# Second attention of a fused two-layer block: scores made twice, heads stacked by DMA, values held stationary

## What was changed

The queries and keys of a head are stacked by DMA from 128 rows into 48 rows (high, high, low against high, low, high), so that one f16 product per head makes the scores; six buffers hold the stacks. The scores are made twice: once with queries in the rows, for the maxima, and once turned, with keys in the rows. For the second time the negated maxima, split in two f16 parts, are transposed, copied and sent by DMA into two further rows of the queries' stack, against two rows of a constant in the keys' stack; ScalarE then exponentiates a bank of four heads at once with no bias. The weights are not transposed and not split: the values are the stationary operand (32 columns, f32), four heads side by side in the columns of the array, and the output, which comes out turned, is copied and transposed back. The split of the values in the first attention and the masking of the keys are gone. A product of 256 columns that nothing reads stands ahead of each group of scores; those between the products with the values are gone. The host gives the keys a second time in an order by row within the head.

The diff, cut: of the functions that it replaces only the new lines are shown, since the old ones are printed above.

```diff
@@ -84,6 +84,8 @@
...
     SCALE1 = float(DH) ** -0.5
+    HW, GROUP, STACKS = 32, 4, 6
+    SHARE = 1024.0
...
@@ -148,12 +150,12 @@
...
         bdqs = sb("bdqs", [P, P])
-        parity = sb("parity", [P, 2])
...
         wk1_s = sb("wk1_s", [DH, P])
-        v1h = sb("v1h", [P, T, NH, DH + 1], f16)
-        v1l = sb("v1l", [P, T, NH, DH + 1], f16)
+        VW = DH + 1
+        v1_flat = sb("v1", [P, T * NH * VW + HW - VW])
+        v1 = v1_flat[:, 0:T * NH * VW].rearrange("p (t h e) -> p t h e", h=NH, e=VW)
...
@@ -215,15 +217,17 @@
...
         k1s = take([2, DC, P])
...
         khl = [take([2, DC, P], f16) for _ in range(2)]
...
+        qhl = [take([2, DC, P], f16) for _ in range(2)]
+        kst = [take([NH, P], f16) for _ in range(STACKS)]
+        qst = [take([NH, P], f16) for _ in range(STACKS)]
+        nmh = [take([2, NH], f16) for _ in range(2)]
+        mT = [take([P], f16) for _ in range(2)]
+        pT = take([2, GROUP * P])
+        oT = take([2, GROUP * P])
         o1 = take([2, NH, DH])
...
+        one_rows = take([P], f16)
+        nm1 = take([2, NH])
...
@@ -424,9 +430,28 @@
             def load_keys(k):
...
+                at_least(sp, c_kl, k.t - 1)
                 sp.dma_start(k1s[:, k.p, :, :],
...
+                             keysT[k.t, :, :].rearrange("p (c s) -> p c s", c=DC)).then_inc(c_kin[k.p], 16)
+            def stack(rows, part):
+                return rows[part * DH:(part + 1) * DH, :, :]
+            def keys_stacked(k):
+                at_least(sp, c_st, (k.t + 1 - STACKS) * GROUP)
+                sp.wait_ge(c_kh, k.t + 1)
+                for part in (0, 2):
+                    sp.dma_start(stack(kst[k.t % STACKS], part), khl[k.p][:, 0, :, :]).then_inc(c_kst[k.p], 16)
+                sp.wait_ge(c_kl, k.t + 1)
+                sp.dma_start(stack(kst[k.t % STACKS], 1), khl[k.p][:, 1, :, :]).then_inc(c_kst[k.p], 16)
+            def queries_stacked(k):
+                at_least(sp, c_st, (k.t + 1 - STACKS) * GROUP)
+                sp.wait_ge(c_qc, k.t + 1)
+                for part in (0, 1):
+                    sp.dma_start(stack(qst[k.t % STACKS], part), qhl[k.p][:, 0, :, :]).then_inc(c_qst[k.p], 16)
+                sp.wait_ge(c_ql, k.t + 1)
+                sp.dma_start(stack(qst[k.t % STACKS], 2), qhl[k.p][:, 1, :, :]).then_inc(c_qst[k.p], 16)
...
@@ -440,9 +465,15 @@
...
                                  ).then_inc(back_in[n][j], 16)
-            with sp.Fori(1, T // 2) as i:
-                for p in range(2):
-                    load_keys(Tile(2 * i + p, p, i))
+            sp.wait_ge(const_ready, 3)
+            for t in range(STACKS):
+                sp.dma_start(kst[t][3 * DH:3 * DH + 2, :, :], one_rows[0:2 * NH, :]).then_inc(c_kst[t % 2], 16)
+            def later_loads(k):
+                if k.t > 1:
+                    load_keys(k)
+            steps(sp, T, [(6, keys_stacked), (8, later_loads), (5, queries_stacked)], peel=T)
             def store(b):
...
@@ -573,32 +604,14 @@
             def keys(k):
                 pool.wait_ge(c_kin[k.p], (k.half + 1) * 16)
...
+                if k.half > 0:
+                    pool.wait_ge(c_kst[k.p], kst_from[k.p] + k.half * 48)
...
                                         ALU.subtract).then_inc(c_kl, 1)
...
             def add(k):
...
@@ -649,7 +663,7 @@
...
-            steps(pool, T, [(2, values), (0, add), (4, c_power), (3, later_keys)], peel=T)
+            steps(pool, T, [(6, c_power), (6, later_keys), (0, add)], peel=T)
...
@@ -727,7 +741,7 @@
             def attend(k):
                 pe.wait_ge(a_ptc, k.t + 1)
-                pe.wait_ge(a_vl, k.t + 1)
+                pe.wait_ge(a_vc, k.t + 1)
...
@@ -860,75 +874,73 @@
             def c_transposes(k):
                 pe.wait_ge(c_xn, k.t + 1)
...
+                at_least(pe, c_ql, k.t)
                 for c in range(DC):
...
+                    last = nc.tensor.transpose(bank(0)[:, c * P:(c + 1) * P],
...
             def c_project(k):
                 pe.wait_ge(c_trc, k.t + 1)
...
+                mm(bank(0)[:, 0:D], bdqs[:, :], xT[:, 0, 0:D], start=True, stop=True).then_inc(c_q, 1)
+            def c_scores(g):
                 def step(k):
...
+                    if g == 0:
+                        pe.wait_ge(c_qst[k.p], qst_from[k.p] + (k.half + 1) * 48)
+                        pe.wait_ge(c_kst[k.p], kst_from[k.p] + (k.half + 1) * 48)
+                    at_least(pe, c_sm, k.t * GROUP + g - 1)
+                    idle_products(1, bank(4 + g % 2)[:, 0:256], gate_row[:, 0:256])
+                    for j in range(GROUP):
+                        n = g * GROUP + j
+                        last = mm(bank(4 + g % 2)[:, j * P:(j + 1) * P], qst[k.t % STACKS][0:3 * DH, n, :],
+                                  kst[k.t % STACKS][0:3 * DH, n, :], start=True, stop=True)
+                    last.then_inc(c_s, 1)
...
+            def c_maxima_turned(k):
+                pe.wait_ge(c_m, k.t + 1)
+                at_least(pe, c_mc, k.t)
+                nc.tensor.transpose(bank(1).bitcast(f16)[0:2 * NH, 0:P],
+                                    nmh[k.p].rearrange("p n h -> p (n h)"), ident_h[:, :]).then_inc(c_mt, 1)
+            def c_scores_turned(g):
                 def step(k):
...
+                    if g == 0:
+                        pe.wait_ge(c_mst[k.p], mst_from[k.p] + (k.half + 1) * 16)
+                    at_least(pe, c_e, k.t * GROUP + g - 1)
+                    for j in range(GROUP):
+                        n = g * GROUP + j
+                        last = mm(bank(6 + g % 2)[:, j * P:(j + 1) * P], kst[k.t % STACKS][0:3 * DH + 2, n, :],
+                                  qst[k.t % STACKS][0:3 * DH + 2, n, :], start=True, stop=True)
+                    last.then_inc(c_st, 1)
...
+            def c_values(g):
                 def step(k):
...
+                    if g == 0:
+                        at_least(pe, c_f2, k.t - 1)
+                    pe.wait_ge(c_e, k.t * GROUP + g + 1)
+                    for j in range(GROUP):
+                        h = j % 2 * NBD + 2 * g + j // 2
+                        at = (k.t * NH + h) * VW
+                        last = mm(bank(2 + k.p)[j * HW:(j + 1) * HW, g * P:(g + 1) * P], v1_flat[:, at:at + HW],
+                                  pT[:, g % 2, j * P:(j + 1) * P], start=True, stop=True)
...
+            def c_turned_back(k):
+                pe.wait_ge(c_oc, k.t + 1)
+                for g in range(GROUP):
+                    last = nc.tensor.transpose(bank(2 + k.p)[:, g * P:(g + 1) * P],
+                                               oT[:, k.p, g * P:(g + 1) * P], ident[:, :])
+                last.then_inc(c_ot, 1)
             pe.wait_ge(st_done, 1)
...
+            steps(pe, T, [(1, c_scores_turned(0)), (3, c_scores(0)), (2, c_maxima_turned), (1, c_scores_turned(1)),
+                          (3, c_scores(1)), (0, c_turned_back), (5, c_transposes), (1, c_values(0)),
+                          (1, c_scores_turned(2)), (3, c_scores(2)), (1, c_values(1)), (5, c_project),
+                          (1, c_scores_turned(3)), (3, c_scores(3)), (1, c_values(2)), (1, c_values(3))], peel=T)
             def d_transposes(k):
@@ -1021,7 +1033,7 @@
             def v_copy(k):
...
                 act.copy(v0[:, k.p, :], bank(4 + k.p)[:, 0:D])
-                act.copy(v1h[:, k.t, :, 0:DH],
+                act.copy(v1[:, k.t, :, 0:DH],
...
             def exps(k):
@@ -1133,38 +1145,38 @@
             def c_xcopy(k):
                 act.wait_ge(c_tr, k.t + 1)
...
+                act.copy(xT[:, 0, 0:D], bank(0)[:, 0:D]).then_inc(c_trc, 1)
             def c_qcopy(k):
                 act.wait_ge(c_q, k.t + 1)
...
+                if k.half > 0:
+                    act.wait_ge(c_qst[k.p], qst_from[k.p] + k.half * 48)
+                act.copy(qhl[k.p][:, 0, :, :], bank(0)[:, 0:D].rearrange("p (c s) -> p c s", c=DC)
+                         ).then_inc(c_qc, 1)
+            def c_exp(g):
                 def step(k):
...
+                    act.wait_ge(c_st, k.t * GROUP + (g + 1))
+                    at_least(act, c_v, k.t * GROUP + (g - 1))
+                    act.activation(pT[:, g % 2, :], bank(6 + g % 2), ACT.Exp).then_inc(c_e, 1)
...
+            def c_maxima_copy(k):
+                act.wait_ge(c_mt, k.t + 1)
+                if k.half > 0:
+                    act.wait_ge(c_mst[k.p], mst_from[k.p] + k.half * 16)
+                act.copy(mT[k.p][0:2 * NH, :], bank(1).bitcast(f16)[0:2 * NH, 0:P]).then_inc(c_mc, 1)
+                act.wait_ge(c_mc, k.t + 1)
+                act.dma_start(qst[k.t % STACKS][3 * DH:3 * DH + 2, :, :], mT[k.p][0:2 * NH, :]
+                              ).then_inc(c_mst[k.p], 16)
+            def c_ocopy(k):
+                act.wait_ge(c_v, k.t * GROUP + GROUP)
+                at_least(act, c_ot, k.t - 1)
+                act.copy(oT[:, k.p, :], bank(2 + k.p)).then_inc(c_oc, 1)
```

(152 more changed lines are left out.)

14 lines of the change are left out of this document (removed).

## The computation

```python
x = x + attention0(layernorm(x), ctx, ctx)      # one head of 256, causal
x = x + experts(layernorm(x))                   # 8 experts, top 2
kh, qh, vh = heads(ctx) @ Wk.T, heads(layernorm(x)) @ Wq.T, heads(ctx) @ Wv.T
scores = einsum('bqhd,bkhd->bhqk', qh, kh) / sqrt(16)
x = x + einsum('bhqk,bkhd->bqhd', softmax(scores), vh)
x = x + quantised_ffn(layernorm(x))
```

## The kernel as it stood

| what | value |
| --- | --- |
| median of three runs | 533.67 us (533.62 to 535.82) |
| the profiled execution | 535.37 us, its span 533.7 us |
| busy share of the span | PE 83%, DVE 81%, ACT 58%, POOL 56% |
| second attention: first normalised tile, first output (L1557), last output (L1560) | 317.8, 338.2, 444.2 us from the start |
| stretch 400 to 420 us | of 20 us: DVE busy 19.29, ACT 18.62, PE 17.81, POOL 16.49; granted clock 1.00 |
| stretch 320 to 330 us | DVE busy 4.63 of 10 us, DMA share 0.96, granted clock 0.50 |
| stretch 20 to 60 us, first attention | of 40 us: DVE busy 34.22, PE 33.67, ACT 27.26 |
| f16 products of 128 columns with 128x128 weights (L802) | x1872, 112.5 us busy |

### One profiled run, no edit

The page is one execution under the profiler, slowest core; times in us unless marked ns, Lnnn a source line. Parts: engine busy times, 40 slices in busy tenths (PEclk is TensorE's granted clock), DMA queues, the critical chain, the costliest instruction groups (busy, mean ns, idle before and its releaser), DMA issues.

```text
span 533.7 us, 14026 instructions
## 1 busy us (share of the span) xinstructions
PE 443.6 (83%) x5010; PEld 352.1 (66%) x5010; DVE 432.7 (81%) x980; ACT 309.5 (58%) x774; POOL 296.2 (56%) x478
## 2 busy tenths in 40 slices
PE   4988877827999999999999858889888883887693
PEld 3877765513899999999989745777777762332251
DVE  1788886577699899998999545999999987889893
ACT  2666666625344543445536335999999996255660
POOL 6455578612476666776665377588888830000054
PEclk9999998977899999999999975999999995799998
DMA  8555561331121231112422199000000000000012
GB/s 280 202 200 185 193 229 62 104 50 61 32 70 60 65 118 60 60 59 64 120 62 57 59 193 155 12 14 17 20 20 20 10 2 1 0 0 0 2 55 102
DMA packets 31157, 41.05 MB, mean 77 GB/s; under 512 B 5552, under 2 KB 26320, under 8 KB 31120
## 3 DMA queue, kind: packets, MB, share of 16 engines
q1 hardware_dynamic: 23168, 26.83, 15.5%
q0 software_dynamic: 6912, 13.41, 10.3%
q10 hardware_dynamic: 1040, 0.38, 0.3%
HBM read 31.29 MB, written 9.32 MB: 76 GB/s over the span
## 4 chain that ended last, share of the span: by engine, by line
PE 36%; DVE 23%; ACT 14%; issue 12%; DMA 7%; POOL 5%; DVEq 1%; SPq 1%; ACTq 0%; POOLq 0%
PE ps L802 18%; PE ps L813 7%; ACT region_w L1147 5%; DMA region_r<-in_ctxT 3%; ACT region_w L1156 3%; DVE nm L1539 2%; DVE region_w L1643 2%; DVE region_w L1546 2%; PE ps L709 1%; DVE region_w L1321 1%; DVE region_w L1665 1%; PE ps L791 1%; DMA xs<-in_x 1%; ACT region_w L1140 1%; PE ps L678 1%
## 5 line engine op out<-in xcount | busy, mean ns | idle before, releaser
L802 PE MATMUL ps<-region_r,region_x 128*128 128x128 f16 x1872 | 112.5, 221 | 3.6 <-DVE region_x L1453 2.0
L802 PEld LDWEIGHTS ps<-region_r,region_x 128*128 128x128 f16 x1872 | 109.1, 99 | 5.5 <-issue 2.8
L1147 ACT ACTIVATE region_w<-ps,nm 128x128 f32<-128x128 f32 x256 | 77.2, 434 | 6.9 <-DVE nm L1539 6.9
L560 POOL DMA_INDIRECT planes<-region_r,dest_i x39 | 48.6, 1246 | 42.4 <-DVE region_r L1446 42.4
L1085 ACT ACTIVATE region_r<-ps 128x512 f32<-128x512 f32 x39 | 23.3, 598 | 75.7 <-PE ps L802 75.7
L813 PE MATMUL ps<-region_r 128*128 128x256 f16 x468 | 57.5, 273 | 1.9 <-DVE region_r L1440 1.9
L553 POOL DMA_INDIRECT xg_row<-rows_kept,source_i x39 | 39.8, 1020 | 33.6 <-DVE source_i L1412 17.6
L1546 DVE TENSOR_TENSOR region_w<-ps,region_w 128x512 f16<-128x512 f32 x64 | 43.9, 686 | 7.5 <-ACT region_w L1156 5.1
L813 PEld LDWEIGHTS ps<-region_r 128*128 128x128 f16 x468 | 44.1, 98 | 6.5 <-DVE region_r L1459 2.1
L1539 DVE TENSOR_REDUCE nm<-ps 128x4 f32<-128x512 f32 x64 | 43.5, 682 | 4.0 <-PE ps L884 4.0
L1156 ACT CAST region_w<-ps 128x512 f16<-128x512 f32 x64 | 42.6, 665 | 3.3 <-PE ps L894 3.2
(11 more groups left out here) (257 smaller groups left out, 1035.7 us busy)
## 6 DMA issues: line engine op xcount, KB each, us to landing
region_x<-in_experts SPq DMA_DIRECT2D x10, 768.0 KB, 4.4
stage<-in_experts SPq DMA_DIRECT2D x6, 768.0 KB, 4.4
xs<-in_x SPq DMA_DIRECT2D x4, 512.0 KB, 9.0
region_r<-in_ctxT SPq DMA_DIRECT2D x16, 128.0 KB, 4.3
rows_kept<-region_x SPq DMA_DIRECT2D x16, 128.0 KB, 2.3
region_w<-in_ctxT SPq DMA_DIRECT2D x16, 128.0 KB, 2.1
out_x<-region_r SPq DMA_DIRECT2D x16, 128.0 KB, 1.7
xs<-planes POOLq DMA_DIRECT2D x2, 768.0 KB, 10.2
```

The source lines that it names most:

```text
L560: pool.indirect_dma_start(out=planes[:, :], in_=y_out[:, n % 2, :], in_offset=None, out_offset=bass.IndirectOffsetOnAxis(ap=dest_i[:, n:n ...
L802: last = mm(bank(1 + 2 * k.p + n // HC)[:, n % HC * P:(n % HC + 1) * P], w[:, c, n * P:(n + 1) * P], xgT[:, k.p, (a + c) * P:(a + c + 1) * P],
L1147: last = act.activation(pr1[:, s % 2, j * P:(j + 1) * P], bank(4 + s)[:, j * P:(j + 1) * P], ACT.Exp, bias=nm1[:, s, j:j + 1])
```

## A guess before measuring

The prediction took VectorE to bound the second attention, at 7.1 us a tile. From 533.7 us it took 19 for shorter tiles, added 6 for the start and took 3.5 for the first attention: 517 us, between 507 and 530.

## On the chip

Run time went up by 11.1%.

The time rose from 533.93 us (median of 4 runs, 533.62 to 535.82) to 593.48 us (median of 4, 592.89 to 594.90). The ratio is 1.1111, with a 95% interval from 1.1078 to 1.1144: slower by 59.5 us. The profiled execution has a span of 591.2 us and a mean granted clock of 0.802, against 533.7 us and 0.932 before.

What follows compares the result with a forecast made beforehand.

Steps and rivals of the forecast that it cites:

- Half the clock: Second attention: TensorE, with gaps between short products, granted half its clock; 5.6 us of work become 9.5 or more; slower, chance 0.08.
- TensorE at 5 to 5.6 us a tile: Second attention: short f16 products, f32 products, transposes, projection and readerless products together take TensorE near 5 to 5.6 us.
- The 80 starts that priced the f32 products: L857 started 80 stationary-column products in 3.7 us, so 16 f32 products were put at 0.8 to 1.5 us a tile.
- VectorE down to 4.7 to 5.5 us a tile: Second attention: VectorE loses four 0.69 us subtractions, gains a 0.3 us split; 7.1 becomes 4.7, or up to 5.5.
- 5.8 us from tile to tile, 19 us back: Second attention: three engines near 5 to 5.6 us wait for each other, 5.8 a tile; 15 periods give back 19 us.
- The start, 6 us: Start of the second attention: two DMA hops and a deeper pipeline, while returning rows fill the queues, cost 6 us.
- The first attention, 3.5 us: First attention: dropping the split of the values, 0.43 us a tile, saves 3 to 4 us.

## Looking back

### Why the prediction was wrong

The forecast was 517 us, between 507 and 530, and faster with a chance of 0.88; measured were 593.48 us.

**The main cause: TensorE ran the whole second attention at half its clock.** The change makes its scores with products over 48 or 50 rows. From 344 to 500 us TensorE was busy 155.9 of 156 us at a granted clock of 0.50, and a tile took 10.6 us of TensorE work, against 7.1 us a tile in the kernel before, where VectorE set the pace at a clock of 1.00. With both score products taken over 128 rows, the added rows being zeros, the clock rose from 0.50 to 1.00 by itself, a tile took 5.5 us and the kernel 523.07 us. That edit also brings the products closer together, but a pair of kernels shows that rows matter by themselves: six 512-column products without a reader ahead of each score group left the clock at 0.50 when they used 48 rows (727.7 us), and brought it to 1.00 when they used 128 (606.55 us). Few rows in one kind of product are not enough to lose it: the kernel before made its scores over strips of 32 rows, two strips in turn, beside other products over 128, at the full clock.

**The step that failed** is that the sum priced TensorE, and with it the 5.8 us a tile, at the full clock: it took the granted clock of 1.00 from the stage as it was and applied it to another set of products. Half the clock stood in the forecast as the way to end on the other side, with about 570 us and a chance of 0.08. Its price was about right, 9.5 us a tile or more against 9.63 from one output to the next; the chance was far too low, and the reason is not borne out. It was put down to gaps between short products. But the kernel before, with TensorE idle for 2.2 us of 20, had the full clock; the changed one, busy throughout, had half; and the products over 48 rows that follow each other without a pause left it there. The Trainium skill ("TensorE: Matmul & The Clock Gate", Part 1) says that activity releases the throttle, as a block called PE_HAM sets the clock by "how busy the PE has been recently". The two levels that it names are those of this trace; but here a PE that the profile shows as busy for 156 us stayed at the lower one, and the measurement decides.

**The terms, one by one.**

- *TensorE at 5 to 5.6 us a tile.* Too low even for the full clock. With the waits before the first scores filled and the readerless product doubled to 512 columns the clock held, and a tile took 6.8 us of TensorE. The wider products are 4 x 0.11 = 0.4 us of this, so that the change as it stands would take about 6.4 (an estimate). The short products themselves cost what was forecast: where nothing changes ahead of them, four take 0.43 us at half the clock, over 48 rows and over 128 alike, and 0.22 us at the full clock (seen over 128 rows). What the sum put at nothing is the change of form between products: behind products of other rows or columns a group of four took 0.33 us at the full clock and 0.54 in place of 0.43 at half, and with eight groups of scores and four readerless products a tile has 12 such changes, about 1.3 us. (The 80 starts that priced the f32 products are two instructions a product, and ran in part at half the clock; the term came out within its bounds all the same, 0.36 + 0.36 + 0.57 = 1.3 us.)
- *VectorE down to 4.7 to 5.5 us a tile.* Borne out: where the clock came back and the products used 128 rows, VectorE was busy 19.25 of 20 us, that is 5.3 us in a tile of 5.5, with outputs (432.1 - 354.5) / 15 = 5.2 us apart.
- *5.8 us from tile to tile, 19 us back.* Right at the full clock, in part by luck: there the outputs were 6.25 us apart with the doubled readerless product, so about 5.8 without the 0.4. They are closer than TensorE's 6.4 us a tile because scores are made three tiles ahead, and the last tiles have none left to make; that work lies ahead of the first output, in the next term.
- *The start, 6 us.* Mis-sized. The first output came at 359.0 us in place of 338.4, and still at 356.3 us with the clock held and at 354.5 us in the kernel with 128 rows, although that one reached the full clock before it (its clearing of the rows, 12 writes of about 0.9 us on VectorE, is part of this). The first scores wait 7.82 us for a stack's DMA, at a DMA share near 1.2 in which the returning rows are still being moved; a tile then passes a second DMA hop and two more stages, and three tiles' scores are made ahead. So the term is 16 to 21 us.
- *The first attention, 3.5 us.* Mis-sized too. From its first finished tile to its last it took 95.4 - 22.6 = 72.8 us before and 95.5 - 23.9 = 71.6 after, and the last tile was finished no earlier: nothing was gained. VectorE, which waited 9.9 us in all for the copy of the values, now waits 9.2 us for the scores of that attention.

Without the loss of clock the change would have brought nothing. The kernel that held the full clock took 541.98 us, and halving its 64 readerless products again would give back 64 x 0.11 = 7 us: about 535 us by this estimate, against 533.93 before. So half the clock is about 58 us of the 59.5 that were lost, and the longer start uses up what the shorter tiles give. The stacked scores paid only with the array's rows filled.

What stays open: why a change of form costs about 0.1 us, and how much of the rise with 128 rows is due to the rows and how much to the closer products. Also not tried was taking only one of the two score products over 128 rows.

### What to carry to other kernels

A granted clock read from a stage belongs to that stage's products: when a change replaces a stage's products, above all by products over few rows, price TensorE at both levels of the clock, and do not take a busy PE for a sign that the full one will come. Look at the granted clock first when TensorE is newly on the whole chain of waits. Where an operand leaves rows of the array unused, taking the product over all 128 rows with zeros costs no columns; here it took 70 us off. Count the places where products of different rows or columns follow each other, and put a price on them.

### What the runs showed of the hardware that was not expected

- Zero rows count: products over 48 or 50 rows left the clock at 0.50, and the same products with zeros in the other rows brought it to 1.00 (593.48 against 523.07 us); part of this may be that they also follow more closely.
- A change in the rows or columns that the products use costs about 0.1 us: four f16 products of 128 columns over 48 or 50 rows took 0.54 us behind products of another form and 0.43 behind their own at 1.2 GHz, and four over 128 rows took 0.33 us behind products with 32 stationary columns and 0.22 behind products of 128 at 2.4 GHz. Where nothing changes, 48 rows are as quick as 128 (0.43 us for four at 1.2 GHz).
- The state at entry can decide: one and the same mix stayed at 0.50 through the stage when it came in at 0.50 (605.37 us, five runs), and stayed at 1.00 when it came in at 1.00 (541.98 us, four runs).
- Four f32 products with 32 stationary columns side by side took, by the chain and with the change of form in it, 0.36 us at the full clock and 0.59 us at half (eight instructions in the trace).
